# The first layer's start in a four-stage transformer kernel: load order, projection order, placing transfers, and identity turns on TensorE

## The diff under test

SyncE's loads are reordered: the first block's tokens come as two transfers of one tile each, then the key and value weights and the first quarter of the query weights, then the other three quarters and the second block's tokens, then the feed-forward weights and adapters; the output weights and the third and fourth block's tokens follow behind the first placings. The host lays the query weights out by quarter, with the columns of a quarter ordered by dimension first and head second, so that each part of a query tile has 16 x 8 rows of dimension and head. The bounce buffer holds the part ahead of the row. Placing a tile takes two transfers in place of seven: one writes parts 0 and 1 three times over (96 rows), one writes part 2 (16 rows). TensorE projects the first query tile ahead of keys and values; the third and fourth tiles of the first block are split, stored and placed in the steps, as in the other blocks. The second block's statistics and the bias rows move to other places in VectorE's list. TensorE multiplies the identity by itself 28 times into bank 3, which nothing reads before it is written anew, ahead of the first tokens' turn.

The diff, cut to its core (declarations of semaphores and the shape `[P, JT, KD, P]` of the query weights' tiles are left out):

```diff
@@ -316,18 +316,22 @@
     def sync(sp):
...
         rows = dram["x"].rearrange("(n p) d -> p n d", p=P)
-        sp.dma_start(X[:, 0:BT, :], rows[:, 0:BT, :]).then_inc(x_in[0], 16)
-        sp.dma_start(wkv_raw[:, :, :], dram["wkv0"]).then_inc(kv_in, 16)
-        sp.dma_start(wq_raw[:, :, :], tiled("wq0")).then_inc(wq_in, 16)
-        for b in range(1, NB):
-            sp.dma_start(X[:, b * BT:(b + 1) * BT, :], rows[:, b * BT:(b + 1) * BT, :]).then_inc(x_in[1], 16)
+        for t in range(BT):
+            sp.dma_start(xrow(0, t), rows[:, t, :]).then_inc(x_in[t], 16)
+        sp.dma_start(wkv_raw[:, :, :], dram["wkv0"]).then_inc(kv_q0_in, 16)
+        sp.dma_start(wq_raw[:, 0, :, :], dram["wq0"][0]).then_inc(kv_q0_in, 16)
+        sp.dma_start(wq_raw[:, 1:JT, :, :], dram["wq0"][1:JT].rearrange("j p k n -> p j k n")).then_inc(q_x1_in, 16)
+        sp.dma_start(X[:, BT:2 * BT, :], rows[:, BT:2 * BT, :]).then_inc(q_x1_in, 16)
         sp.dma_start(wf_raw[:, :, :], tiled("wf0")).then_inc(wf_in, 16)
...
         sp.dma_start(bf_raw[:, :, :], tiled("bf0")).then_inc(wf_in, 16)
+        send_q(sp, 0, 0)
+        place_q(sp, 0, 0)
         sp.dma_start(wo_raw[:, :, :], tiled("wo0")).then_inc(wo_in, 16)
-        for j in range(JT):
-            send_q(sp, 0, j)
-            place_q(sp, 0, j)
+        send_q(sp, 0, 1)
+        place_q(sp, 0, 1)
+        for b in range(2, NB):
+            sp.dma_start(X[:, b * BT:(b + 1) * BT, :], rows[:, b * BT:(b + 1) * BT, :]).then_inc(x_in[2], 16)
         for i in range(END):
@@ -339,29 +343,30 @@
...
                 place_q(sp, b + 1, 1)
-            if 1 <= b < NB and s == 1:
+            if within(b) and s == 1:
                 send_q(sp, b, 2)
-            if 1 <= b < NB and s == 2:
+            if within(b) and s == 2:
                 send_q(sp, b, 3)
                 place_q(sp, b, 2)
-            if 1 <= b < NB and s == 5:
+            if within(b) and s == 5:
                 place_q(sp, b, 3)
     def send_q(sp, b, j):
...
         if b:
-            sp.wait_ge(q_in[j], 16 * len(Q_PARTS) * b)
-        sp.dma_start(bounce[j], q_stage[j % 2][:, :, :]).then_inc(q_sent[j % 2], 16)
+            sp.wait_ge(q_in[j], 32 * b)
+        sp.dma_start(bounce[j].rearrange("s p q -> p s q"), q_stage[j % 2][:, :, :]).then_inc(q_sent[j % 2], 16)
     def place_q(sp, b, j):
...
             sp.wait_ge(st_b, PAIRS * (b - 1) + PPJ * (j + 1))
-        parts = bounce[j].rearrange("(h d) s q -> s d h q", d=HD0)
-        for slot, part in enumerate(Q_PARTS):
-            sp.dma_start(q_aug[slot * HD0:(slot + 1) * HD0, 8 * j:8 * j + 8, :], parts[part]).then_inc(q_in[j], 16)
+        rows = bounce[j].rearrange("s (d h) q -> (s d) (h q)", d=HD0).rearrange("(a r) n -> a r n", a=1)
+        heads = slice(8 * j, 8 * j + 8)
+        sp.dma_start(q_aug[0:6 * HD0, heads, :], rows[:, 0:2 * HD0, :].to_broadcast([3, 2 * HD0, 8 * TB])).then_inc(q_in[j], 16)
+        sp.dma_start(q_aug[6 * HD0:ROWS, heads, :], rows[0, 2 * HD0:3 * HD0, :]).then_inc(q_in[j], 16)
     def place_max(sp, g):
@@ -388,11 +393,11 @@
...
             ln1.inverse(pl, t, minus_half)
-        for j in range(JT):
-            pool_q_lo(pl, 0, j)
-        pool_v(pl, 0)
+        pool_q_lo(pl, 0, 0)
         for t in range(BT):
             ln1.inverse(pl, BT + t, minus_half)
+        pool_q_lo(pl, 0, 1)
+        pool_v(pl, 0)
         for i in range(END):
@@ -476,7 +481,7 @@
...
             pool_q_lo(pl, b + 1, s - 10)
-        if 1 <= b < NB and s in (0, 1):
+        if within(b) and s in (0, 1):
             pool_q_lo(pl, b, 2 + s)
@@ -486,23 +491,31 @@
     def scalar(act):
         sync_consts(act)
-        act.wait_ge(kv_in, 16)
+        act.wait_ge(kv_q0_in, 32)
         act.activation(wkv[0][:, :, :], wkv_raw[:, :, :], ACT.Copy).then_inc(w_hi, 1)
-        act.wait_ge(wq_in, 16)
-        for j in range(JT):
-            act.activation(wq[0][:, :, j * P:(j + 1) * P], wq_raw[:, :, j * P:(j + 1) * P], ACT.Copy).then_inc(w_hi, 1)
+        act_wq(act, 0)
         for t in range(BT):
             act_xT(act, 0, t, t)
+        act_wq(act, 1)
+        act_q(act, 0, 0)
+        act_wq(act, 2)
+        act_q_mid(act, 0, 0)
+        act_wq(act, 3)
         act_kv(act, 0, 2)
         act_k_mid(act, 0)
-        for j in range(JT):
-            act_q(act, 0, j)
-            act_q_mid(act, 0, j)
+        act_q(act, 0, 1)
+        act_q_mid(act, 0, 1)
         act.wait_ge(small_in, 144)
...
         act.activation(bias_hi[:, :], bias_raw[:, :], ACT.Copy).then_inc(rows_made, 1)
+        act_q(act, 0, 2)
         for i in range(END):
             act_step(act, i)
+
+    def act_wq(act, j):
+        if j:
+            act.wait_ge(q_x1_in, 32)
+        act.activation(wq[0][:, j, :, :], wq_raw[:, j, :, :], ACT.Copy).then_inc(w_hi, 1)
     def act_xT(act, b, t, bank):
@@ -626,9 +639,9 @@
...
             act_q(act, b + 1, 2)
-        if 1 <= b < NB and s == 0:
+        if within(b) and s == 0:
             act_q(act, b, 3)
-        if 1 <= b < NB and s in (0, 1):
+        if within(b) and s in (0, 1):
             act_q_mid(act, b, 2 + s)
@@ -657,39 +670,43 @@
...
     def vector(dve):
-        dve.wait_ge(x_in[0], 16)
         for t in range(BT):
+            dve.wait_ge(x_in[t], 16)
             ln1.stats(dve, t, xrow(0, t))
             ln1.moments(dve, t)
+        ln1.apply(dve, 0, xrow(0, 0), x_tok[:, 0, :])
         lo_part(dve, wkv[0][:, :, :], wkv[1][:, :, :], wkv_raw[:, :, :], w_hi, 1, qkv_lo)
-        for t in range(BT):
-            ln1.apply(dve, t, xrow(0, t), x_tok[:, t, :])
+        ln1.apply(dve, 1, xrow(0, 1), x_tok[:, 1, :])
         dve_wq(dve, 0)
...
             dve_xT(dve, 0, t, t)
-        for j in range(1, JT):
-            dve_wq(dve, j)
+        dve_wq(dve, 1)
+        dve.wait_ge(q_x1_in, 32)
+        ln1.stats(dve, BT, xrow(1, 0))
+        ln1.moments(dve, BT)
+        dve_q(dve, 0, 0)
+        dve_wq(dve, 2)
+        dve_wq(dve, 3)
         dve_k(dve, 0, 2)
+        ln1.stats(dve, BT + 1, xrow(1, 1))
         dve_k_lo(dve, 0)
+        ln1.moments(dve, BT + 1)
+        dve_q(dve, 0, 1)
         dve_v(dve, 0)
-        for j in range(JT):
-            dve_q(dve, 0, j)
+        for t in range(BT):
+            dve_a1(dve, 1, t)
         dve.wait_ge(small_in, 144)
+        dve_q(dve, 0, 2)
+        for i in range(END):
+            dve_step(dve, i)
+
+    def dve_wq(dve, j):
+        lo_part(dve, wq[0][:, j, :, :], wq[1][:, j, :, :], wq_raw[:, j, :, :], w_hi, 1 + j + 1, qkv_lo)
+
+    def dve_bias(dve):
         dve.wait_ge(rows_made, 2)
...
                                  ALU.mult, ALU.add).then_inc(masks_made, 1)
-        dve.wait_ge(x_in[1], 16 * (NB - 1))
-        for t in range(BT):
-            ln1.stats(dve, BT + t, xrow(1, t))
-            ln1.moments(dve, BT + t)
-        for t in range(BT):
-            dve_a1(dve, 1, t)
-        for i in range(END):
-            dve_step(dve, i)
-
-    def dve_wq(dve, j):
-        cols = slice(j * P, (j + 1) * P)
-        lo_part(dve, wq[0][:, :, cols], wq[1][:, :, cols], wq_raw[:, :, cols], w_hi, 1 + j + 1, qkv_lo)
     def dve_a1(dve, b, t):
@@ -856,6 +873,8 @@
...
             dve_gates(dve)
+        if b == 0 and s == 1:
+            dve_bias(dve)
     def dve_stats(dve, b, s):
@@ -864,6 +883,8 @@
...
             t = (s - 3) // 4
+            if b == 0 and t == 0:
+                dve.wait_ge(x_in[2], 16 * (NB - 2))
             ln1.stats(dve, (b + 2) * BT + t, xrow(b + 2, t))
@@ -879,16 +900,19 @@
     def tensor(pe):
         pe.wait_ge(consts_in, 16)
+        for n in range(28):
+            pe.transpose(ps[3][:, 0:P], ident[:, :], ident[:, :])
         for t in range(BT):
             pe_xT(pe, 0, t, t)
+        pe.wait_ge(xT_lo, BT)
+        pe_q(pe, 0, 0)
         pe.wait_ge(qkv_lo, 1)
         pe_kv(pe, 0, 2)
-        pe_q(pe, 0, 0)
+        pe_q(pe, 0, 1)
         pe_v(pe, 0)
-        for j in range(1, JT):
-            pe_q(pe, 0, j)
+        pe_q(pe, 0, 2)
+        pe_q(pe, 0, 3)
         pe.wait_ge(small_in, 144)
-        pe.wait_ge(masks_made, 1)
         pe.wait_ge(ones_made, 2)
@@ -924,7 +948,7 @@
...
         for k in range(KD):
-            last = split_product(pe, ps[6 + j % 2][:, 0:TB], (wq[0][:, k, j * P:(j + 1) * P], wq[1][:, k, j * P:(j + 1) * P]),
+            last = split_product(pe, ps[6 + j % 2][:, 0:TB], (wq[0][:, j, k, :], wq[1][:, j, k, :]),
                                  (xT[0][:, k, :], xT[1][:, k, :]), k == 0, k == KD - 1)
@@ -936,7 +960,7 @@
...
         if s % PPJ == 0 and x == 0:
-            pe.wait_ge(q_in[s // PPJ], 16 * len(Q_PARTS) * (b + 1))
+            pe.wait_ge(q_in[s // PPJ], 32 * (b + 1))
         if g >= 2:
@@ -1021,6 +1045,8 @@
...
             pe.wait_ge(x1T_lo, b * BT + t + 1)
+            if b == 0 and t == 0:
+                pe.wait_ge(masks_made, 1)
             pe.matmul(ps[6 + t][:, :], ones[:, :], bias_hl[:, :], start=True, stop=False)
@@ -2147,7 +2173,7 @@
...
```

(10 more changed lines are left out.)

## The program it belongs to

```python
x = x + layernorm(attn0(layernorm(x), Wq, Wkv, Wo))
x = x + layernorm(ffn0(layernorm(x), W, bias, A, Bf, coeffs, scales))
x = x + layernorm(attn1(layernorm(x), Wq, Wk, Wv, Wo))
x = x + layernorm(swiglu(layernorm(x), W_gate, W_up, W_down))

def attn0(h):                       # h: (blocks, 256, 512)
    q = (h @ Wq).reshape(b, s, 32, 16)
    k, v = split(h @ Wkv)           # one head of 16 for all 32
    scores = einsum('bhqd,bkd->bhqk', q, k) * 16 ** -0.5 + alibi
    attn = softmax(where(causal, scores, -inf))
    return einsum('bhqk,bkd->bqhd', attn, v) @ Wo
```

## The kernel as it stood

| what | value |
|---|---|
| median of three runs | 1187.85 us (1183.77 to 1189.68) |
| the profiled execution's own time | 1190.48 us |
| span of the profile | 1188.7 us |
| PE busy | 1075.5 us, 90% of the span |
| DVE (VectorE) / ACT (ScalarE) / POOL (GpSimd) busy | 737.5 / 617.4 / 623.3 us |
| chain that ended last, by engine | PE 66%, DVE 7%, ACT 2%, issue 2%, POOL 2% |
| load of the query weights, 1024 KB | 8.6 us from issue to landing |
| `q_bounce<-q_stage`, x16, 192 KB each | 1.9 us from issue to landing (median) |
| `q_aug<-q_bounce`, x112, 64 KB each | 2.2 us from issue to landing (median) |

### Profiler output for the unedited kernel

One profiled execution on the slowest core, in us unless ns is written; L12 is line 12 of the kernel. 1 busy time (PEld: TensorE's weight loads), 2 busy tenths in 40 slices (PEclk: granted clock), 3 DMA queues, 4 the chain that ended last, 5 costly groups with the idle time before them and its releaser, 6 DMA issues.

```text
span 1188.7 us, 22841 instructions
## 1 busy us (share of the span) xinstructions
PE 1075.5 (90%) x7400; PEld 934.9 (79%) x7400; DVE 737.5 (62%) x2271; ACT 617.4 (52%) x1463; POOL 623.3 (52%) x720
## 2 busy tenths in 40 slices
PE   4678897886799999999999999999999978999995
PEld 3366675655789999999999999999999856888884
DVE  3778787748676666565666666565665765433446
ACT  3477677743557565656666675666566531111110
POOL 1488888863536355544544463554446224544444
PEclk9698899987999999999999999999999988999998
DMA  7211202012001011001001110110000100111101
GB/s 256 61 58 36 75 25 71 17 61 96 34 4 54 1 37 54 31 4 53 35 0 53 35 53 0 35 53 13 23 0 2 53 1 29 52 54 53 53 1 71
DMA packets 36920, 50.38 MB, mean 42 GB/s; under 512 B 4835, under 2 KB 26225, under 8 KB 35827
## 3 DMA queue, kind: packets, MB, share of 16 engines
q1 hardware_dynamic: 36240, 49.27, 12.3%
q10 hardware_dynamic: 614, 0.29, 0.1%
HBM read 44.10 MB, written 5.24 MB: 42 GB/s over the span
## 4 chain that ended last, share of the span: by engine, by line
PE 66%; DVE 7%; ACT 2%; issue 2%; POOL 2%; DVEq 0%; ACTq 0%; POOLq 0%
PE bank L177 21%; PE bank L178 21%; PE bank L179 21%; PE bank L1455 3%; DVE turn_tok L1243 1%; DVE q_sum L1725 1%; DVE post_six L1225 1%; ACT prob L1624 1%; DVE XT_lo L1313 1%; POOL prob L1901 1%; PE bank L1434 1%; DVE pre_six L1225 1%; DVE acc L1243 0%; POOL q_rot L1893 0%; DVE ln_six L133 0%
## 5 line engine op out<-in xcount | busy, mean ns | idle before, releaser
L177 PE MATMUL bank<-XT_hi,w_hi 128*128 128x256 f32 x768 | 221.3, 288 | 9.2 <-DVE v_lo L1734 5.4
L179 PE MATMUL bank<-XT_hi,w_lo 128*128 128x256 f32 x768 | 217.9, 284 | 0.0
L178 PE MATMUL bank<-XT_lo,w_hi 128*128 128x256 f32 x768 | 217.7, 284 | 0.0
L177 PEld LDWEIGHTS bank<-XT_hi,w_hi 128*128 128x128 f32 x768 | 146.7, 191 | 9.8 <-DVE v_lo L1734 5.6
L1624 ACT ACTIVATE prob<-prob,neg_max 128x128 f32<-128x128 f32 (+1 forms) x256 | 113.4, 445 | 67.6 <-DVE neg_max L1744 67.6
L178 PEld LDWEIGHTS bank<-XT_lo,w_hi 128*128 128x128 f32 x768 | 146.5, 191 | 0.0
L179 PEld LDWEIGHTS bank<-XT_hi,w_lo 128*128 128x128 f32 x768 | 146.4, 191 | 0.0
L1901 POOL TENSOR_SCALAR prob<-prob,row_inv 128x128 f32<-128x128 f32 (+1 forms) x256 | 138.8, 560 | 4.2 <-DVE row_inv L1752 4.2
L1893 POOL TENSOR_TENSOR q_rot<-q_rot,sin 128x512 f32<-128x512 f32 x64 | 82.7, 1292 | 88.1 <-ACT q_rot L1591 88.1
L425 POOL TENSOR_TENSOR prob_lo<-prob,prob_hi 128x768 f16<-128x768 f32 x64 | 105.1, 1646 | 15.2 <-ACT prob_hi L576 15.2
L177 PE MATMUL bank<-wo_hi,oT_hi 128*128 128x512 f32 x256 | 107.5, 420 | 5.5 <-DVE oT_lo L1760 3.3
(11 more groups left out here) (195 smaller groups left out, 3196.0 us busy)
## 6 DMA issues: line engine op xcount, KB each, us to landing
wo_raw<-in_wo_dram SPq DMA_DIRECT2D x9, 1024.0 KB, 4.8
ffn_raw<-in_ffn_w_dram SPq DMA_DIRECT2D x11, 768.0 KB, 4.3
w_raw<-in_w_dram SPq DMA_DIRECT2D x8, 1024.0 KB, 6.0
q_aug<-q_bounce SPq DMA_DIRECT2D x112, 64.0 KB, 2.2
w_raw<-in_w_dram SPq DMA_DIRECT2D x8, 512.0 KB, 4.1
q_bounce<-q_stage SPq DMA_DIRECT2D x16, 192.0 KB, 1.9
X<-in_x_dram SPq DMA_DIRECT2D x4, 512.0 KB, 9.2
out_dram<-X SPq DMA_DIRECT2D x8, 256.0 KB, 2.0
```

Of the source, the lines that this page charges most:

```text
L177: pe.matmul(out, lh, rh, start=first, stop=False)
L178: pe.matmul(out, lh, rl, start=False, stop=False)
L179: return pe.matmul(out, ll, rh, start=False, stop=last)
```

## Timing with the edit

Change in run time: +2.0%.

The changed kernel took 1210.17 us (median of four runs, 1205.29 to 1212.61) and the kernel before 1186.11 us (median of four) beside it: ratio 1.0201, 95% interval 1.0179 to 1.0223, slower. The profiled execution has a span of 1210.8 us, where before it was 1188.7. A profile is one execution.

What follows compares the result with a forecast made beforehand. Before the first attention steps a chain of hand-overs, not engine time or bandwidth, was taken as the limit. 12 us of earlier masks, less 1 for work moved into the steps, plus 2 from the clock: 1187.85 - 13 = about 1175 us, range 1168 to 1182.

Steps and rivals of the forecast that it cites:

- The head start up to the placing: Before the first attention steps: identity turns end near 10.5 us, first query tile projected by about 15 and stored by 19.
- placed by 22, scores can then start near 23: First query tile's placing lands by 22 us, TensorE starts scores near 23 where before it was 32.56.
- The counter-case: Two placing transfers land later than seven did: 1 to 1.5 us per 16 tiles, about 1195 us; chance of slower 0.03.
- The clock: Between 25 and 52 us, granted clock 0.62 before: shorter TensorE idle time gains about 2 us.
- The rest of the sum: Masks start near 25 us, 12 earlier; work moved into the steps gives back about 1; a front shift reaches the end.
- The identity turns: Ahead of the first tokens' turn: 28 turns finish a little after the tokens are ready, costing about 1 us.

## Afterwards

### Why the prediction was wrong

I predicted 1175 us, 1168 to 1182; it was 1210.17, 2.0% slower than before (1.0179 to 1.0223).

- **The head start up to the placing: right.** I put the end of the identity turns near 10.5 us and the first query tile stored in the DRAM buffer by 19. The turns ended at 9.87 us, and the store had landed and the placing was issued at 18.21.
- **The step that failed: "placed by 22, scores can then start near 23".** That leaves 3 us from the store to the landing of the placing, near the 2.2 us of the old 64 KB transfers. The broadcast transfer has its three copies as its outermost dimension, and its DMA share of 0.19 (62 to 76 GB/s) fits three of the 16 engines. Scores started at 29.65 us, 11.4 us after the issue. The store of the second query tile, queued behind it, took 11.5 us, and what VectorE does ahead of its masks of the scores hangs on that store; so the masks started at 33.24, 3.7 us earlier than before in place of 12. Part of these 11.4 us may be the output weights' load, which stands behind the placing: all 16 engines were busy from 22 to 27 us.
- **What it does to the steps was not in the sum at all.** Such placings recur for all 16 query tiles, and other transfers queue behind each: the stores of query tiles and the 2 KB transfers of row maxima. TensorE waited 25.4 us for the maxima, 6.7 before, and the 64 attention steps took 228.2 us, 199.2 before. That is +29.0 us, more than the whole of the 22.1 us between the two profiles' spans. Of it 19.5 us are TensorE without work and 9.5 us the same 1585 matmuls at a lower granted clock (0.85, 0.93 before).
- **The main cause, shown: the broadcast form of the placing transfer.** With the same rows written by three transfers of 32 rows in place of one broadcast of 96, and all else of the change kept, the kernel took 1177.29 us and not 1210.17, with steps of 196.8 us and 2.1 us of waiting for the maxima; that is 0.9928 of before (0.9903 to 0.9953). With the two placing transfers alone put into the kernel before, it took 1218.09 us, 1.0278 of before (1.0225 to 1.033). With two copies in the broadcast transfer and not three, the share fell to 0.14 and 0.12, which fits two engines, and the time stayed at 1.0242 of before (1.0208 to 1.0276).
- **The counter-case was named and priced too low.** I wrote that placings landing later could cost 1 to 1.5 us for each of 16, half of the head start lost, about 1195 us. These terms do not even add up to 1195: 16 to 24 us less half of the head start, 6 us, on top of 1187.85 are 1198 to 1206. The steps lost 29.0 / 16 = 1.8 us per placing, two thirds of the head start was gone (8.3 of 12 us), and I had given the slower side a chance of 0.03. The Trainium skill ("DMA: Bandwidth & Descriptors", section "Why a DMA increments its semaphore by 16 and not by 1") has the rule that the slowest dimension of the two patterns sets the number of engines; the shares of 0.19 with three copies and 0.12 to 0.14 with two agree.
- **The clock: the wrong way.** I expected a gain of 2 us from a TensorE with shorter idle time between 25 and 52 us. There the granted clock was 0.57 after, 0.62 before, with TensorE idle for 8.56 us at the first placing alone; with the placing in 32-row transfers it was 0.75. Over all 64 steps the lower clock is in the 9.5 us above, so it is about a third of what the steps lost. It came with the waits: with three transfers of 32 rows the steps' granted clock was 0.92 and the same matmuls took 165.6 us.
- **The rest of the sum was too high even without that fault.** With the placing as three transfers of 32 rows, masks started at 27.05 us and not 25, with the second query tile's store at 5.6 us, and the gain was 8.2 us (1185.48 - 1177.29), not 13. With the seven old transfers and all else of the change the kernel took 1183.55 us, 0.9989 of before (0.9964 to 1.0015), though the first row maximum came 8 us earlier. I had assumed that a shift at the front reaches the end; here most of it did not. In the profiles the steps took 4.5 us longer than before, but the profiled execution of before is itself 5.0 us above that kernel's median (1190.48 against 1185.48), so where the head start goes stays open.
- **The identity turns: no effect.** I charged them 1 us. Taking them out of the kernel with three transfers of 32 rows gave 1177.69 us against 1177.29. They held the tokens back by 1.5 us and gave back 1.0 us in the tokens' own turning and 1.2 us in the first query tile's projection.

### What to carry to other kernels

Fewer transfers are better only if each still spreads over the DMA engines: before merging several transfers into one with a broadcast, look at what its outermost dimension becomes, and read the DMA share while it is alone in flight (here 3 / 16 = 0.19). A slow transfer also costs what is queued behind it, so look for small transfers on the same queue, at what waits for them, and at the clock that TensorE has after such waits. A head start of some microseconds at the front of a pipeline is worth what the pipeline's own pace leaves of it; measure it at the pipeline's end.

### What the runs showed of the hardware

One DMA engine moved between 18 and 25 GB/s with runs of 4 KB from DRAM, if the shares are read as two and three engines: 37 and 49 GB/s with two copies, 62 and 76 GB/s with three. While all 16 were busy with the first placing and a load (226 GB/s), it was 14 GB/s. TensorE waited up to 7.2 us for transfers of 2 KB issued behind such a placing, though most of the 16 engines were idle (share 0.19). TensorE's pace at the start: 28 identity turns from 4.6 us on took 5.03 us, and the tokens' eight turns behind them 1.04 us; without work ahead of them the same eight took 2.03 us, half that pace, and the projections stayed 0.21 us apart until 16.52 us and were 0.12 apart from 16.67 on. The granted clock in the profile's rows is 1.00 in both kernels between 8 and 17 us, so that column did not show this slow stretch; the distances between the starts did.
